# An expert layer on one Trainium2 core: the last 42 inner columns computed with half the tokens on each row half

### What is the reference?

```python
def _L1_ffn_ref(x, router_w, w1, w2, w3):
    ...
    h1 = jnp.einsum('nc,ehc->neh', flat, w1)
    h3 = jnp.einsum('nc,ehc->neh', flat, w3)
    h = jax.nn.silu(h1) * h3
    y = jnp.einsum('neh,ech->nec', h, w2)
    out = jnp.einsum('ne,nec->nc', gates, y)
    return out.reshape(B, T, C)
```

### Which lines change?

The last of the six chunks holds 42 real columns. Before, gate and linear columns of that chunk were two matmuls of 256 tokens. Now one weight tile holds the 42 gate columns and, from column 64, the 42 linear columns; on rows 0 to 63 it takes tokens 0 to 127, and a tile with the two swapped takes tokens 128 to 255 on rows 64 to 127. Gate and linear values of a token so lie in one bank, on the two partition halves. `silus` and `gated` do that unit in three operations in place of one, and `down` does the last two chunks in four matmuls of 128 tokens in place of two of 256, with w2 of the last chunk stored twice. In the last unit, `up` takes the short chunk first.

```diff
--- before.py
+++ after.py
@@ -27,8 +27,9 @@
 ROW_SLOTS = 2
 WIDE = 128
 DUMP = 2 * T
-WROW = 2 * CH * P + CH * C
 W2_AT = CH * P
+WROW = W2_AT + (CH + 1) * C
+LAST = C
 NU = CH // 2
 W_SLOTS = 4
 X_SLOTS = 8
@@ -226,7 +227,7 @@
         tile_row = sb("tile_row", [P, ROUNDS], U32)
 
         xin = sb("xin", [P, X_SLOTS, 2, ROW])
-        wbuf = sb("wbuf", [P, W_SLOTS, CH * P + CH * C])
+        wbuf = sb("wbuf", [P, W_SLOTS, WROW])
         xs = sb("xs", [P, 2, MT])
         silu = sb("silu", [P, NU, 512])
         units = sb("units", [P, 2, NU, 512])
@@ -869,13 +870,16 @@
                     banks_free(t, q, *FIRST_IN[t])
                 else:
                     pe.wait_ge(unit_ready, NU * (t - 1) + q + 1)
-                for ch in range(2):
+                for ch in ((1, 0) if q == NU - 1 else (0, 1)):
                     at = (2 * q + ch) * P
+                    short = 2 * q + ch == CH - 1
                     for half, bank in enumerate((h1_ps[q], h3_ps[q])):
                         part = slice(half * C, (half + 1) * C)
-                        last = mm(bank[:, ch * MT:(ch + 1) * MT], wbuf[part, t % W_SLOTS, at:at + P],
-                                  xs[part, t % 2, :], start=True, stop=True)
-                        if ch == 1:
+                        n = P if short else MT
+                        first = half * P if short else 0
+                        last = mm(bank[:, ch * MT:ch * MT + n], wbuf[part, t % W_SLOTS, at:at + P],
+                                  xs[part, t % 2, first:first + n], start=True, stop=True)
+                        if ch == (0 if q == NU - 1 else 1):
                             last.then_inc((h1_ready, h3_ready)[half], 1)
 
             def down(t):
@@ -883,11 +887,18 @@
                     y_banks_free(*FIRST_IN[t])
                 wait(pe, ysum_ready, 2 * (t - 1))
                 pe.wait_ge(unit_ready, NU * (t + 1))
-                for q in range(NU):
+                for q in range(NU - 1):
                     for ch in range(2):
                         at = W2_AT + (2 * q + ch) * C
-                        last = mm(y_bank(t)[ch * C:(ch + 1) * C, 0:MT], wbuf[:, t % W_SLOTS, at:at + C],
-                                  units[:, t % 2, q, ch * MT:(ch + 1) * MT], start=q == 0, stop=q == NU - 1)
+                        mm(y_bank(t)[ch * C:(ch + 1) * C, 0:MT], wbuf[:, t % W_SLOTS, at:at + C],
+                           units[:, t % 2, q, ch * MT:(ch + 1) * MT], start=q == 0, stop=False)
+                for ch in range(2):
+                    for half in range(2):
+                        at = W2_AT + (CH - 2 + ch * (1 + half)) * C
+                        first = MT if ch == 1 else half * P
+                        last = mm(y_bank(t)[half * C:(half + 1) * C, half * P:(half + 1) * P],
+                                  wbuf[:, t % W_SLOTS, at:at + C], units[:, t % 2, NU - 1, first:first + P],
+                                  start=False, stop=ch == 1)
                 last.then_inc(down_done, 1)
 
             def turn_results(t):
@@ -1132,7 +1143,13 @@
                 n = NU * t + q
                 act.wait_ge(h1_ready, n + 1)
                 wait(act, unit_ready, n - NU + 1)
-                f(silu[:, q, :], h1_ps[q], ACT.Silu).then_inc(silu_ready, 1)
+                if q < NU - 1:
+                    f(silu[:, q, :], h1_ps[q], ACT.Silu).then_inc(silu_ready, 1)
+                else:
+                    f(silu[:, q, 0:MT], h1_ps[q][:, 0:MT], ACT.Silu)
+                    f(silu[C:P, q, MT:MT + P], h1_ps[q][0:C, MT:MT + P], ACT.Silu)
+                    act.wait_ge(h3_ready, n + 1)
+                    f(silu[0:C, q, MT:MT + P], h3_ps[q][C:P, MT:MT + P], ACT.Silu).then_inc(silu_ready, 1)
 
             def burst(i, part, between):
                 first, end = BURSTS[i, part]
@@ -1555,7 +1572,13 @@
                 dve.wait_ge(h3_ready, n + 1)
                 if q == 0:
                     wait(dve, down_done, t - 1)
-                tt(units[:, t % 2, q, :], h3_ps[q], silu[:, q, :], ALU.mult).then_inc(unit_ready, 1)
+                if q < NU - 1:
+                    tt(units[:, t % 2, q, :], h3_ps[q], silu[:, q, :], ALU.mult).then_inc(unit_ready, 1)
+                else:
+                    tt(units[:, t % 2, q, 0:MT], h3_ps[q][:, 0:MT], silu[:, q, 0:MT], ALU.mult)
+                    tt(units[C:P, t % 2, q, MT:MT + P], h1_ps[q][C:P, MT:MT + P], silu[C:P, q, MT:MT + P], ALU.mult)
+                    tt(units[0:C, t % 2, q, MT:MT + P], h3_ps[q][0:C, MT:MT + P], silu[0:C, q, MT:MT + P], ALU.mult)\
+                        .then_inc(unit_ready, 1)
 
             def gate_out(t):
                 dve.wait_ge(y_turned, t + 1)
@@ -1832,12 +1855,22 @@
 def packed_weights(inputs):
     import numpy as np
 
-    w = np.zeros((NE, P, CH * P + CH * C), np.float32)
-    w[:, 0:C, 0:HID] = np.asarray(inputs["L1_ffn_w1"]).transpose(0, 2, 1)
-    w[:, C:P, 0:HID] = np.asarray(inputs["L1_ffn_w3"]).transpose(0, 2, 1)
-    w2 = np.zeros((NE, CH * P, C), np.float32)
-    w2[:, 0:HID, :] = np.asarray(inputs["L1_ffn_w2"]).transpose(0, 2, 1)
-    w[:, :, W2_AT:] = w2.reshape(NE, CH, P, C).transpose(0, 2, 1, 3).reshape(NE, P, CH * C)
+    w = np.zeros((NE, P, WROW), np.float32)
+    full = (CH - 1) * P
+    rest = HID - full
+    w1 = np.asarray(inputs["L1_ffn_w1"]).transpose(0, 2, 1)
+    w3 = np.asarray(inputs["L1_ffn_w3"]).transpose(0, 2, 1)
+    w2 = np.asarray(inputs["L1_ffn_w2"]).transpose(0, 2, 1)
+    w[:, 0:C, 0:full] = w1[:, :, 0:full]
+    w[:, C:P, 0:full] = w3[:, :, 0:full]
+    w[:, 0:C, full:full + rest] = w1[:, :, full:]
+    w[:, 0:C, full + LAST:full + LAST + rest] = w3[:, :, full:]
+    w[:, C:P, full:full + rest] = w3[:, :, full:]
+    w[:, C:P, full + LAST:full + LAST + rest] = w1[:, :, full:]
+    down = W2_AT + (CH - 1) * C
+    w[:, :, W2_AT:down] = w2[:, 0:full].reshape(NE, CH - 1, P, C).transpose(0, 2, 1, 3).reshape(NE, P, -1)
+    w[:, LAST:LAST + rest, down:down + C] = w2[:, full:]
+    w[:, 0:rest, down + C:down + 2 * C] = w2[:, full:]
     return w
```

### Where does the old version spend its time?

How to read it: one execution, slowest core, us unless ns; L and a number is a source line. 1 busy time by engine, 2 the same in 40 slices (tenths; PEclk the granted TensorE clock), 3 DMA queues, 4 the chain that set the end, 5 groups by cost and what they waited for, 6 DMA issues and landing times.

```text
span 755.4 us, 14149 instructions
## 1 busy us (share of the span) xinstructions
PE 626.2 (83%) x4582; PEld 471.4 (62%) x4582; DVE 476.8 (63%) x1206; ACT 362.7 (48%) x710; POOL 366.4 (49%) x378
## 2 busy tenths in 40 slices
PE   1487788888489798799999999979987999999950
PEld 1466677777266675668657776657665677777730
DVE  2236677778427775577767877577666555555535
ACT  1133546456155454555557564655555554454520
POOL 2202232666802627764873548544755744334340
PEclk9759797969569899999999999999997999999985
DMA  2000000011133314242351516041632855555509
GB/s 77 14 15 1 14 1 16 19 43 61 39 122 103 109 44 125 101 148 92 109 152 47 171 43 201 26 130 59 180 101 88 235 168 161 155 164 162 163 8 332
DMA packets 46617, 75.50 MB, mean 100 GB/s; under 512 B 7488, under 2 KB 30048, under 8 KB 46544
## 3 DMA queue, kind: packets, MB, share of 16 engines
q1 hardware_dynamic: 35600, 57.67, 25.5%
q0 software_dynamic: 8640, 12.74, 5.0%
q10 hardware_dynamic: 2304, 4.20, 1.5%
HBM read 58.56 MB, written 16.47 MB: 99 GB/s over the span
## 4 chain that ended last, share of the span: by engine, by line
PE 49%; DVE 14%; POOL 14%; issue 13%; ACT 4%; DMA 4%; SPq 1%; POOLq 0%; ACTq 0%; DVEq 0%
PE bk L876 17%; PE bk L889 9%; POOL expert_rows L539 8%; PE bk L786 3%; DVE units L1558 3%; PE bk L660 3%; PE bk L751 2%; PE bk L725 2%; PE bk L831 2%; PE bk L681 2%; PE bk L776 2%; DMA srow<-expert_results 2%; POOL expert_results L547 2%; PE bk L896 1%; PE bk L714 1%
## 5 line engine op out<-in xcount | busy, mean ns | idle before, releaser
L876 PE MATMUL bk<-xs,wbuf 64*128 64x256 f32 x1704 | 209.7, 390 | 8.3 <-DVE units L1558 4.3
L547 POOL DMA_INDIRECT expert_results<-yout,xin x142 | 140.5, 990 | 138.2 <-DVE yout L1569 103.6
L1558 DVE TENSOR_TENSOR units<-bk,silu 128x512 f32<-128x512 f32 x213 | 143.9, 688 | 88.0 <-ACT silu L1135 87.2
L876 PEld LDWEIGHTS bk<-xs,wbuf 64*128 64x128 f32 x1704 | 161.4, 189 | 53.7 <-issue 26.3
L539 POOL DMA_INDIRECT expert_rows<-srow,pos x128 | 129.2, 1009 | 70.6 <-issue 35.6
L1135 ACT ACTIVATE silu<-bk 128x512 f32<-128x512 f32 x213 | 124.9, 596 | 76.5 <-PE bk L876 76.3
L889 PE MATMUL bk<-units,wbuf 128*64 128x256 f32 x852 | 108.6, 390 | 3.8 <-DVE ysum L1565 3.5
L889 PEld LDWEIGHTS bk<-units,wbuf 128*64 128x64 f32 x852 | 55.3, 137 | 39.3 <-issue 11.2
L1129 ACT ACTIVATE ysb<-bk 128x256 f32<-128x256 f32 x71 | 27.2, 383 | 85.5 <-PE bk L889 85.5
L494 POOL TENSOR_TENSOR rr<-vare,c_mhalf 128x16 f32<-128x16 f32 x8 | 23.5, 2935 | 77.5 <-DVE vare L1338 77.5
L725 PE MATMUL bk<-kblk,qt 65*128 65x256 f32 x128 | 34.6, 399 | 6.1 <-DVE ssub L1390 6.0
(11 more groups left out here) (192 smaller groups left out, 950.1 us busy)
## 6 DMA issues: line engine op xcount, KB each, us to landing
wbuf<-in_weights SPq DMA_DIRECT2D x71, 576.0 KB, 3.9
xin<-expert_rows SPq DMA_DIRECT2D x71, 130.0 KB, 3.5
expert_results<-yout,xin POOLq DMA_INDIRECT x142, 3.1
xg<-in_x SPq DMA_DIRECT2D x8, 256.0 KB, 2.8
expert_rows<-srow,pos POOLq DMA_INDIRECT x128, 2.4
srow<-expert_results SPq DMA_DIRECT2D x8, 256.0 KB, 5.3
srow<-expert_results ACTq DMA_DIRECT2D x8, 256.0 KB, 6.1
out<-hid ACTq DMA_DIRECT2D x8, 256.0 KB, 5.6
```

The costliest lines, as they stand in the source:

```text
L547: g.indirect_dma_start(results[:, :], bass.IndirectOffsetOnAxis(ap=xin[:, t % X_SLOTS, h, ROW - 1:ROW].bitcast(U32), axis=0), yout[:, t % ...
L876: last = mm(bank[:, ch * MT:(ch + 1) * MT], wbuf[part, t % W_SLOTS, at:at + P], xs[part, t % 2, :], start=True, stop=True)
L1558: tt(units[:, t % 2, q, :], h3_ps[q], silu[:, q, :], ALU.mult).then_inc(unit_ready, 1)
```

### How fast was the old version?

| what | before |
|---|---|
| median of 3 runs | 755.34 us (755.22 to 755.76) |
| span of the profiled execution | 755.4 us |
| PE busy | 626.2 us (83%), 4582 matmuls |
| VectorE (DVE) busy | 476.8 us (63%) |
| ScalarE (ACT) busy | 362.7 us (48%) |
| GpSimd (POOL) busy | 366.4 us (49%) |
| chain that ended last | PE 49%, DVE 14%, POOL 14%, issue 13%, ACT 4%, DMA 4% |
| `up` matmuls (L876) | 1704, 209.7 us busy |
| `down` matmuls (L889) | 852, 108.6 us busy |

### Did it help?

Run time went up by 0.92%.

The change made the kernel slower: 762.88 us (median of 4; 760.9 to 764.73) against 755.28 us beside it (753.66 to 755.76), a ratio of 1.0092, 95% interval 1.007 to 1.0113.

A forecast was written before the change was run, and what follows sets the result against it. The prediction took TensorE to pace the bursts: -6 us from its matmuls and +2 us back from VectorE's work in mixed tiles summed to -4 us, so 751.2 us, range 747.5 to 755.8.

The forecast's parts named there:

- the second term: Mixed tiles: VectorE's added 14 us beside attention work gives back some 2 us; pure bursts have room.
- the first step of the list: In the bursts TensorE sets the pace, so a tile's gain or loss there counts 71 times.
- the first term: TensorE's matmuls in `up` and `down`: net -0.09 us a tile, 71 times, -6 us.
- A tile saves 0.11 us in `up`: `up`: a row-half pair costs 0.233 us, the short pair 0.123 us, so -0.11 us a tile.
- `down` loses 0.02 us: `down`: four short matmuls replace two long ones, a 0.24 us pair becoming two of about 0.13, +0.02.
- VectorE gets 0.31 us more a tile: VectorE's last unit: 0.69 us becomes one operation of some 0.42 and two of 0.29, +0.31 a tile.
- the longer latency just fits: Burst end: 0.6 us more latency fits the 0.58 us between the last product and the `down` needing it.
- give back some 2 us: The 45 mixed tiles, where VectorE also carries attention work: its 14 us more costs some 2 us.
- The other side: Mixed bursts: VectorE falls behind TensorE, handing most of 14 us to scores and convolution: 759 us; slower 0.15.

The follow-up runs named there:

- TensorE's part alone: Kernel after, but the last unit's silu and product are one 128x512 operation each, as before; ratio 0.9944 to the kernel before.

### Why the prediction of a gain was wrong

The main cause: the last unit's silu and product became three operations each, which adds 0.35 us a tile to VectorE's order and about as much to ScalarE's. In the nine bursts that share their time with attention work, and at the end of every burst, TensorE waits for those two, so that their added time reaches it. With the same matmuls but one silu and one product the kernel took 0.9944 of the time before; with all three operations each, 1.0092. The difference is 11.2 us; the new matmuls themselves won 4.2 us.

The prediction added -6 us for TensorE and +2 us for the added operations. Measured were -4.2 and +11.2 us. The step that failed is the second term, the claim that VectorE's added work is hidden but for 2 us, with nothing put down for the ends of bursts and for ScalarE. Behind it stands the first step of the list. That the first term came out near is luck: it took too small a gain a tile and let it count in too many tiles.

1. *TensorE sets the pace in the bursts, so what a tile of it gains counts 71 times.* It was read from the middle of the last burst, where it is true: the tile there went from 4.82 to 4.62 us, and the added operations cost nothing there (110.7 us for those 24 tiles with and without them). It is also true for the 13 tiles inside the mixed bursts as far as TensorE's gain goes. At the two ends of a burst it is not. With TensorE's part alone, these 24 and 13 tiles won 4.9 and 2.7 us, but the 10 last tiles of a burst rose from 19.0 to 20.3 us, and the wait of one such `down` for VectorE's sum from 0.19 to 0.42 us. A saving on an engine that then waits for another is only more waiting.

2. *A tile saves 0.11 us in `up`.* Mis-sized by half: measured 2.79 to 2.58, 0.21 us. The prediction divided 2.79 us by 12 pairs. A tile has 12 matmul calls in `up`, which the trace shows as 24 entries, two for each float32 matmul, so there are 6 pairs of 0.465 us, and halving one saves 0.23 at most. The loads of the short pair hid little of that. The Trainium skill, "TensorEngine Tiling (Array Packing)", Key Properties, says that different tiles of the array can load weights and multiply in parallel; the trace agrees: 1704 loads of 189 ns in `up` took 161.4 us, two at a time.

3. *`down` loses 0.02 us.* In the last burst it was 1.45 us before and is 1.01 + 0.44 = 1.45 after. The two errors of size on TensorE thus made its forecast too small a gain, not too large. Over the whole kernel, though, TensorE's busy time in `down` rose from 108.6 to 111.9 us, of which about 1.3 us is one `down` at the lower clock (the last section).

4. *VectorE gets 0.31 us more a tile.* Nearly right as busy time, 0.422 + 0.294 + 0.283 - 0.688 = 0.31 us, and 0.35 us in its order. The 0.42 us for 256 columns was called halfway between two widths; it is what a straight line through 0.291 us at 128 columns and 0.690 at 512 gives. The Trainium skill, "VectorE: DVE Perf Modes", The TRN2 errata, gives (N+151)/0.96 ns for a float32 `tensor_tensor` add of N elements, and 691 ns measured at 512. Worked out from it for 256 and 128 columns, 424 and 291 ns are estimates; the trace of the products agrees (688, 422 and 283 to 294 ns). Halving the partitions saved nothing: the products of 64x128 took 283 and 294 ns, and those of 128x128, in the kernel before with three products, 281.

5. *At the end of a burst the longer latency just fits into 0.58 us between the last product and the `down` that needs it.* There was no slack. In those 0.58 us VectorE did the copy and the sum of `gate_out` of an earlier tile, which `down` also waits for. They stand in the chain of the kernel before, between the two rows that the prediction read:

```profile
724.22 0.69 DVE units L1558
724.91 0.21 DVE ysum L1563
...
725.14 0.30 DVE ysum L1565
...
725.49 1.52 PE bk L889 x12
```

The last tile of a burst became 2.22 to 2.32 us where it was 1.53 to 1.74, in nine of ten, and ten of them cost 8.2 us by the two traces. With the three operations in these ten tiles only, the kernel took 0.46% of the time before more than with none, 3.5 us.

6. *The 14 us more of VectorE work in the mixed tiles give back some 2 us.* This is the term that was too small. With the three operations in all tiles but the last of each burst the ratio was 1.0035 against 0.9944 with none, 6.9 us; with those in the last tiles that makes 10.4 of the 11.2 us. There are 40 mixed tiles and not 45, which makes the added work 12 us and not 14 and goes the other way than the miss. ScalarE's part was left out of the sum altogether, and the rows that it cited for ScalarE have no line of it. Leaving the silu whole and splitting only the products gave 1.0031, so the split silus cost about 0.61 of the 1.48% between the kernel with one operation each and the one with three, and the split products 0.87.

7. *The other side: VectorE falls behind and passes on most of its added 14 us, 759 us.* The outcome was this one, by part of this mechanism. VectorE did fall behind, but ScalarE adds its share, and the ends of bursts theirs; and the work that waited was not the scores and the convolution. The idle time of TensorE before `up` and `down` rose by 7.1 and 6.9 us, ended mostly by VectorE, while that before the matmuls of the scores (L725, L726 after) went from 6.1 to 5.5 us and no group of the attention or convolution work rose by as much as 0.3.

Within the extra operations, the trace points at the partition halves. Three products that all start at partition 0 took 0.14 us more of VectorE's order than one; the three that go from partition 0 to 64 and back took 0.35. The Trainium skill, "VectorE: DVE Perf Modes", Two Vector instructions with no wait between them, gives as a model that an instruction whose operands start in another quadrant of partitions (32 of them) than the last one's is held until the earlier ones have finished. The trace agrees: the second and third product start 0.44 and 0.30 us after the one before them where they change halves (422 and 294 ns long), and 0.34 and 0.20 us where they don't. The kernel before with three silus and three products over all partitions took 1.0055 of its time. That the rest of the difference is the change of halves was not tried by itself.

### What carries over to other kernels?

Before a saving on the busiest engine is multiplied by the number of tiles, look at the tile at the end of a burst and at one that shares its time with other work: if the engine waits there for another at all, the saving buys waiting, and what was added to the other engine is paid there. A gap in a chain is slack only when the engine that fills it has nothing in its order that the waiter also needs. A layout that halves the streamed columns by putting values on the two partition halves can be paid for behind TensorE: here a product's time went by its columns and a fixed part (688 ns for 512 columns, 281 for 128) and not by its partitions.

### What did the runs show of the hardware?

Small VectorE and ScalarE operations overlapped their neighbours where they covered the same partitions, and did not where the partition half changed. For VectorE the starts are given above. On ScalarE the silu behind the one of 128x256 (0.38 us long) started 0.28 us after it when it covered the same partitions (726.32 and 726.60, in the kernel before with three silus), and 0.39 us after it when it wrote from partition 64 on (730.80 and 731.19, in the kernel after); neither has a wait of the program between. The two last silus started 0.15 us apart in the first of these kernels (726.60 and 726.75) and 0.28 us apart in the second (731.19 and 731.47), but there the last one also waits for a second bank of PSUM, so that this pair doesn't separate the two.

In some runs a longer wait cost TensorE its clock as well. These are stretches of the kernel after (us, busy time of the engines, granted clock, DMA share, GB/s), at the burst end where VectorE also does the tile schedule:

```profile
507.00:511.00 4.00, 0.62 (x10) 0.36 (x6) 3.63 (x18) 0.38 (x1) 0.34 (x1) 0.98 0.10 22
511.00:515.00 4.00, 3.77 (x21) 2.63 (x22) 0.86 (x4) 0.38 (x1) 2.34 (x3) 0.59 0.88 260
```

and its timeline:

```profile
511.23 1.98 PE L893 MATMUL bk<-units,wbuf 128*64 128x256 f32 x8 [3.61 <-DVE ysum L1588]
```

Near the end of 3.61 us of waiting the clock fell to its lower level, 1.2 GHz (granted 0.84 from 510.5 to 511 us, and 0.50 from 511 to 514); the matmuls took 1.98 us where they take 1.08. In the kernel before TensorE waited 2.38 us at this place, and the stretch behind it (502 to 506 us) kept a granted clock of 1.00; so it did after 2.59 us with the new matmuls and one silu and one product. With the three operations in the last tiles only it waited 2.93 us and the clock fell too (0.63 from 503 to 507 us). The Trainium skill, "TensorE: Matmul & The Clock Gate", What's actually happening, calls the lower level the default state that activity releases; the fall after idle time agrees. The slower `down` there cost about 1.3 us (511.23 to 513.99 us, against 430.03 to 431.48 at the end of another burst), which is part of the 11.2 us.
